# Three small operations move between GpSimd and VectorE in a fused attention and RWKV kernel, and the call order is renewed

## The chip, the cores and the metric

The kernel runs on the 8 cores of one Trainium2 chip. A core has TensorE (PE for matmuls, PEld for its weight loads), VectorE (DVE), ScalarE (ACT), GpSimd (POOL) and SyncE (SP). Each engine works off its own list of instructions in order; semaphores tie the lists together. The metric is the device time of one execution in microseconds, taken on the slowest of the 8 cores. Two groups of four sequences fall to each core, and no core waits for another.

## The reference

The input has 64 sequences of 64 tokens and 256 channels. First comes a cross attention (32 query heads, 8 key and value heads of 8 channels, softmax, output product, residual, layer norm), then an RWKV layer: layer norm, token shift, five mixes of each token with the one ahead of it, products for r, k, v, g and the decay w, a recurrence over the 64 tokens for each head, a norm over each head's 8 channels, a gate, an output product and a gated feed-forward part. What the change touches, shortened:

```python
g = silu(x5[:, :, 4] @ Wg.T)                       # g / (1 + exp(-g))
def step(s, rkvw):                                 # s: 8 x 8 for each head
    a = k_t[..., None] * v_t[..., None, :]
    out = einsum('bhk,bhkd->bhd', r_t, u * a + s)
    return a + w_t[..., None] * s, out
att = ((att - mean) * rsqrt(var + EPS)) * gn_w + gn_b
x = x + att * g @ Wo.T
```

The term r, u, a is a bonus of the current token: the sum over a head of r times u times k, times v.

## The kernel before, in words

Everything is fp32. A core holds two groups of 4 sequences (256 tokens), called 0 and 1 by the first argument `i` of each helper; the second argument is a sequence, a pair of state rows (`d`, 0 to 3) or a half of the tokens (`m`, 0 or 1). Most tiles are 128 partitions by 512 columns (two halves of the channels by 256 tokens), a token half is 128x256.

The whole work is a few dozen helpers on each engine (lines 270 to 1180), each of which waits for constant semaphore values and issues one to a few instructions. At the end of every engine's part stands the list of its calls, written out by hand. There are no loops and no queue other than these lists, so the order of the lists sets what runs beside what. The attention of the groups comes first (`qk`, `softmax`, `expo`, `tr`, `pt_ev`, `pv`), then `wo`, layer norms, the mixes (`w2mm`, `mixes`, `add_x`), the products (`v1mm`, `k1mm`, `r1mm`, `gmm`), the recurrence, and the output stage with the feed-forward part.

The recurrence: for each pair `d` of value channels `vrep` spreads v over the partitions by a matmul into PSUM, `outer` (DVE, L743, 128x1008) multiplies by k, `scan` (DVE, L752, two instructions of 128x512) runs over the tokens, and `receivep` (POOL, L1163, 128x1024) multiplies by r, for the last pair of group 1 `receive` on DVE (L757). `acc` on PE sums over the heads' k channels.

The gate: `ge` (ACT, L1011) writes exp(-g) into the tile `gg`, `gatep` (POOL, L1151) adds one and clips, `gatef` (ACT) inverts by log and exp, `ggate` (DVE, L732) multiplies with g. `gatew` (ACT) makes two tiles of it: `ggb` with the bias of the head norm, and `gg` with its weight. After the norm of the heads `xhgf` (DVE) multiplies by `gg` and `gate` (DVE, L770) by the reciprocal deviation. The output product `wo1` adds to the same PSUM columns into which `wob` has put the product of `ggb` with the same weights; that is how the bias gets in. `res2` (DVE, L774) adds the residual.

The bonus: `rk1f` (POOL, L1156) makes r times k, `rukmm` (PE) sums it over a head with u as weights, `bonusf` (DVE, L737) multiplies by v, and `acc` adds to that.

## Time and profile before

| what | value |
|---|---|
| median of 3 timed runs | 126.12 us (125.99 to 126.27) |
| profiled execution | 126.58 us; its slowest core spans 124.8 us |
| the cores' spans | 122.9 to 124.8 us |
| busy on the slowest core | PE 113.8 us (91%), DVE 94.8 (76%), ACT 78.2 (63%), POOL 58.9 (47%) |

A busy share is a mean over stages of different kinds, and PE's also holds matmuls that stand in its pipeline. The page belongs to core 4, the slowest of the profiled execution. The views of the trace can be asked for any core; all times in them count from the start of that core's span. An instruction's row gives its start and duration; an idle time before it and what ended that stand in brackets where there was some. In PE's rows one matmul call of 256 columns counts as two passes.

### The profile page before, as it was taken

Reading aid. Unit: us, or ns where it says so; the run is one execution under the profiler, and the core shown is the slowest. Engines: PE = TensorE matmul, PEld = TensorE weight load, DVE = VectorE, ACT = ScalarE, POOL = GpSimd, SP = SyncE. Lnnn points to the kernel's source line nnn. Section 1 sums busy time; section 2 is a strip of 40 time slices with the busy share of each in tenths; the row PEclk is TensorE's granted clock in tenths of the full one; section 3 lists DMA queues with packets and bytes.
Section 4 is the critical chain, followed back from the end, with each engine's and each line's share of the span. In section 5 each row is a group of like instructions: output and inputs, shape, how many; then the busy total and the mean of one; then the engine's idle time right before and its main releaser. Section 6 shows DMA issues by size and latency. Waiting matters only on the chain.

```text
span 124.8 us, 2427 instructions; the slowest of 8 cores (122.9 to 124.8 us)
## 1 busy us (share of the span) xinstructions
PE 113.8 (91%) x874; PEld 76.5 (61%) x874; DVE 94.8 (76%) x188; ACT 78.2 (63%) x198; POOL 58.9 (47%) x66
## 2 busy tenths in 40 slices
...
DMA packets 3484, 6.73 MB, mean 54 GB/s; under 512 B 1040, under 2 KB 1936, under 8 KB 3216
## 3 DMA queue, kind: packets, MB, share of 16 engines
...
q14 instruction: 5, 0.04, 0.1%
...
## 4 chain that ended last, share of the span: by engine, by line
PE 37%; DVE 29%; POOL 9%; ACT 9%; DMA 6%; issue 6%; ACTq 1%; DVEq 0%; POOLq 0%
PE bank L283 33%; DMA cst<-consts 6%; POOL wide L1163 6%; DVE wide L752 4%; DVE mx L631 4%; DVE wide L635 3%; DVE wide L743 3%; DVE stat L654 3%; PE bank L346 2%; POOL small L1151 2%; DVE mid L694 1%; DVE mid L682 1%; DVE mid L788 1%; DVE mid L774 1%; POOL mid L1179 1%
## 5 line engine op out<-in xcount | busy, mean ns | idle before, releaser
L283 PE MATMUL bank<-mid,w_sb 128*128 128x256 f32 (+3 forms) x160 | 28.7, 370 | 2.7 <-issue 0.8
L283 PEld LDWEIGHTS bank<-mid,w_sb 128*128 128x128 f32 (+2 forms) x160 | 21.8, 190 | 10.3 <-issue 4.7
L1181 POOL TENSOR_TENSOR mid<-mid,xn 128x512 f32<-128x512 f32 x8 | 9.8, 1235 | 26.0 <-DVE mid L720 25.7
L752 DVE TENSOR_TENSOR_SCAN wide<-bank,wide 128x512 f32<-128x512 f32 x16 | 18.5, 1205 | 0.3
L1163 POOL TENSOR_TENSOR wide<-small,wide 128x1024 f32<-128x1024 f32 x7 | 16.3, 2360 | 0.7 <-DVE wide L752 0.7
L283 PE MATMUL bank<-wide 128*128 128x512 f32 x32 | 16.0, 608 | 0.6 <-ACT wide L860 0.5
L283 PE MATMUL bank<-w_sb,mid 128*128 128x256 f32 x64 | 15.6, 384 | 0.4 <-DVE mid L770 0.3
L283 PEld LDWEIGHTS bank<-w_sb,mid 128*128 128x128 f32 x64 | 11.6, 190 | 3.1 <-ACT mid L961 0.8
L631 DVE TENSOR_REDUCE mx<-bank 128x8 f32<-128x512 f32 x16 | 10.9, 684 | 3.2 <-PE bank L283 3.1
L743 DVE TENSOR_TENSOR wide<-small,bank 128x1008 f32<-128x1008 f32 x8 | 9.5, 1190 | 4.4 <-PE bank L283 4.4
L635 DVE TENSOR_TENSOR wide<-bank,mx 128x512 f32<-128x512 f32 x16 | 11.1, 691 | 1.1
L866 ACT ACTIVATE wide<-wide 128x512 f32<-128x512 f32 x16 | 9.6, 628 | 2.9 <-DVE wide L635 2.9
L1146 POOL TENSOR_TENSOR mid<-mid 128x256 f32<-128x256 f32 x3 | 2.2, 727 | 19.0 <-DVE mid L801 18.8
L872 ACT COPY wide<-bank 128x512 f32<-128x512 f32 x16 | 9.2, 580 | 2.4 <-PE bank L346 2.2
L283 PE MATMUL bank<-small,cst 32*128 32x512 f32 x32 | 8.9, 633 | 1.8 <-DVE wide L743 1.8
L346 PEld LDWEIGHTS bank<-cst,wide 128*128 128x128 f32 x64 | 7.3, 141 | 4.6 <-issue 4.4
L1075 POOL TENSOR_TENSOR wide<-small,cst 128x512 f32<-128x512 f32 x6 | 6.6, 1116 | 7.1 <-DMA cst<-consts 7.1
L346 PE MATMUL bank<-cst,wide 128*128 128x128 f32 x64 | 9.8, 279 | 0.0
L283 PE MATMUL bank<-wide,cst 128*32 128x128 f32 (+1 forms) x160 | 8.8, 338 | 0.0
L283 PEld LDWEIGHTS bank<-wide 128*128 128x128 f32 x32 | 5.1, 190 | 4.7 <-issue 2.5
L887 ACT ACTIVATE stat<-stat,eps 128x1 f32<-128x1 f32 x12 | 3.5, 294 | 7.0 <-DVE stat L656 7.0
L283 PE MATMUL bank<-w_sb,small 128*64 128x64 f32 (+1 forms) x80 | 6.6, 266 | 0.0
...
## 6 DMA issues: line engine op xcount, KB each, us to landing
...
```

The lines of the kernel that those rows point to most:

```text
L283: return nc.tensor.matmul(out, lhsT, rhs, start=start, stop=stop, skip_group_check=True)
L346: last = nc.tensor.transpose(T[i]["bank"][2][:, p * P:(p + 1) * P], T[i]["prob"][b % 2][:, at:at + P], C["ident"])
L631: v.tensor_reduce(m, sc, AXX, ALU.max).then_inc(S["mx"], 1)
L635: v.tensor_tensor(t["prob"][b % 2][:, gp * GROUP:(gp + 1) * GROUP].rearrange("p (k s) -> p k s", k=KV), sc, m.unsqueeze(2).broadcast_to([P ...
L654: v.bn_stats(stats(T[i], k, m), tile(src, m)).then_inc(S[done], 1)
L743: v.tensor_tensor(columns(T[i]["a"], d)[:, :, :, 1:L], for_both_columns(T[i]["k1"])[:, :, :, 0:L - 1], columns(T[i]["vrep"][:, :], 0)[:, : ...
L752: v.tensor_tensor_scan(column(T[i]["a"], j), T[i]["bank"][0][:, :], column(T[i]["a"], j), 0.0, ALU.mult, ALU.add).then_inc(S["s"], 1)
L866: s.activation(probs, probs, ACT.Exp).then_inc(S["exp"], 1)
L872: s.copy(T[i]["probT"][b % 2][:, gp * GROUP:(gp + 1) * GROUP], T[i]["bank"][2][:, :]).then_inc(S["pt_ev"], 1)
L1075: g.tensor_tensor(T[i]["kbd"][:, b * GROUP:(b + 1) * GROUP].rearrange("p (k s) -> p k s", k=KV), T[i]["kT"][:, b * L:(b + 1) * L].unsqueez ...
L1163: g.tensor_tensor(a, for_both_columns(T[i]["r1"]), a, ALU.mult).then_inc(S["rsp"], 1)
L1181: g.tensor_tensor(seqs(T[i]["mix"][n]), seqs(T[i]["mix"][n]), now(T[i]["xn1"][:, :]), ALU.add)\
```

## The change

It moves `gatep` of both groups from POOL to DVE (the form of it that DVE uses elsewhere, `one_plus`), and r times k of the second group from POOL to DVE (`rk1d`, with a semaphore of its own; `rk1f(0)` stays on POOL). For the first group the bias of the head norm, times the gate, is no longer put into PSUM by `wob` but added by POOL to the gated tile (`gateb`, between `gate` and `wo1`); `wo1(0, m)` then waits for POOL and opens its PSUM region itself, as `varg(0, m)` does its own. `wob(1, m)` stays. All four call lists are written anew. Left out of the diff are the names of the two new semaphores (`rk1d`, `ygp`) and the attention part of ACT's list.

```diff
--- before.py
+++ after.py
...
@@ -496,7 +496,7 @@
 
             def rukmm(i):
 
-                pe.wait_ge(S["rk1"], i + 1)
+                pe.wait_ge(S["rk1" if i == 0 else "rk1d"], 1)
                 pe.wait_ge(S["s8u"], 2)
                 pe.wait_ge(S["gg"], i + 1)
                 for c in range(2):
@@ -518,7 +518,7 @@
 
             def varg(i, m):
                 pe.wait_ge(S["sqg"], 2 * i + m + 1)
-                mm(of_bank(T[i], 3, m), C["mean8"], tile(T[i]["sq2"], m), False, True).then_inc(S["varg_mm"], 1)
+                mm(of_bank(T[i], 3, m), C["mean8"], tile(T[i]["sq2"], m), i == 0, True).then_inc(S["varg_mm"], 1)
 
             def wob(i, m):
 
@@ -530,10 +530,10 @@
 
             def wo1(i, m):
 
-                pe.wait_ge(S["yg"], 2 * i + m + 1)
+                pe.wait_ge(S["ygp"], m + 1) if i == 0 else pe.wait_ge(S["yg"], m + 3)
                 for c in range(2):
                     last = mm(T[i]["bank"][3 - m][:, E:2 * E], tile(T[i]["xhg"], m)[:, c * P:(c + 1) * P],
-                              W["woo"].rearrange("p (c n) -> p c n", c=2)[:, c, :], False, c == 1)
+                              W["woo"].rearrange("p (c n) -> p c n", c=2)[:, c, :], i == 0 and c == 0, c == 1)
                 last.then_inc(S["wo1_mm"], 1)
 
             def tr2(i, m):
@@ -576,21 +576,21 @@
                     mm(T[i]["bank"][3][:, 0:TOK], T[i]["xgd"][:, 0:P], T[i]["xgd"])
                 pe.wait_ge(S["zeros"], 1)
 
-            warm(0, 5); v_proj(0); k_proj(0); q_proj(0); k_proj(1); qk(0, 0, 0); qk(0, 0, 1); q_proj(1)
-            tr(0, 0, 0); qk(0, 1, 0); qk(0, 1, 1); tr(0, 0, 1); v_proj(1); qk(0, 2, 0); qk(0, 2, 1)
-            tr(0, 1, 0); pv(0, 0); tr(0, 1, 1); qk(0, 3, 0); qk(0, 3, 1); tr(0, 2, 0); qk(1, 0, 0); qk(1, 0, 1)
-            tr(0, 2, 1); pv(0, 1); tr(0, 3, 0); qk(1, 1, 0); qk(1, 1, 1); pv(0, 2); tr(0, 3, 1); tr(1, 0, 0)
-            qk(1, 2, 0); pv(0, 3); qk(1, 2, 1); tr(1, 0, 1); wo(0, 0); wo(0, 1); centerw(0); tr(1, 1, 0)
-            qk(1, 3, 0); tr(1, 1, 1); pv(1, 0); tr1(0, 0); tr(1, 2, 0); qk(1, 3, 1); tr1(0, 1); pv(1, 1)
+            warm(0, 5); k_proj(0); v_proj(0); q_proj(0); k_proj(1); v_proj(1); qk(0, 0, 0); qk(0, 0, 1)
+            q_proj(1); qk(0, 1, 0); tr(0, 0, 0); qk(0, 1, 1); tr(0, 0, 1); qk(0, 2, 0); qk(0, 2, 1)
+            tr(0, 1, 0); pv(0, 0); qk(0, 3, 0); tr(0, 1, 1); qk(0, 3, 1); qk(1, 0, 0); tr(0, 2, 0); pv(0, 1)
+            qk(1, 0, 1); tr(0, 2, 1); qk(1, 1, 0); tr(0, 3, 0); pv(0, 2); qk(1, 1, 1); tr(0, 3, 1); tr(1, 0, 0)
+            qk(1, 2, 0); pv(0, 3); qk(1, 2, 1); tr(1, 0, 1); wo(0, 0); wo(0, 1); tr(1, 1, 0); centerw(0)
+            qk(1, 3, 0); tr(1, 1, 1); pv(1, 0); tr(1, 2, 0); qk(1, 3, 1); tr1(0, 0); tr1(0, 1); pv(1, 1)
             tr(1, 2, 1); w1mm(0); tr(1, 3, 0); pv(1, 2); tr(1, 3, 1); w2mm(0, 0); w2mm(0, 1); w2mm(0, 2)
-            w2mm(0, 3); pv(1, 3); w2mm(0, 4); wo(1, 0); dec1(0); wo(1, 1); v1mm(0); k1mm(0); r1mm(0); tr1(1, 0)
-            dec2(0); tr1(1, 1); vrep(0, 0); w1mm(1); vrep(0, 1); gmm(0); w2mm(1, 0); w2mm(1, 1); w2mm(1, 2)
-            w2mm(1, 3); vrep(0, 2); w2mm(1, 4); v1mm(1); vrep(0, 3); dec1(1); k1mm(1); r1mm(1); dec2(1)
-            vrep(1, 0); rukmm(0); vrep(1, 1); gmm(1); vrep(1, 2); acc(0, 0); acc(0, 1); vrep(1, 3); wob(0, 0)
-            wob(0, 1); varg(0, 0); varg(0, 1); rukmm(1); wob(1, 0); wob(1, 1); wo1(0, 0); acc(1, 0); acc(1, 1)
-            tr2(0, 0); varg(1, 0); wo1(0, 1); varg(1, 1); fkmm(0, 0); wo1(1, 0); wo1(1, 1); tr2(0, 1)
-            frmm(0, 0); fvmm(0, 0); tr2(1, 0); frmm(0, 1); tr2(1, 1); fkmm(0, 1); fkmm(1, 0); frmm(1, 0)
-            frmm(1, 1); fkmm(1, 1); fvmm(0, 1); fvmm(1, 0); fvmm(1, 1)
+            w2mm(0, 3); pv(1, 3); w2mm(0, 4); wo(1, 0); wo(1, 1); dec1(0); v1mm(0); k1mm(0); r1mm(0); tr1(1, 0)
+            tr1(1, 1); dec2(0); vrep(0, 0); w1mm(1); vrep(0, 1); gmm(0); w2mm(1, 0); w2mm(1, 1); w2mm(1, 2)
+            vrep(0, 2); w2mm(1, 3); w2mm(1, 4); v1mm(1); dec1(1); vrep(0, 3); k1mm(1); r1mm(1); dec2(1)
+            vrep(1, 0); rukmm(0); gmm(1); vrep(1, 1); acc(0, 0); vrep(1, 2); acc(0, 1); vrep(1, 3); varg(0, 0)
+            varg(0, 1); rukmm(1); wo1(0, 0); wob(1, 0); wob(1, 1); acc(1, 0); acc(1, 1); tr2(0, 0); varg(1, 0)
+            varg(1, 1); wo1(0, 1); fkmm(0, 0); wo1(1, 0); wo1(1, 1); tr2(0, 1); frmm(0, 0); fvmm(0, 0)
+            tr2(1, 0); tr2(1, 1); frmm(0, 1); fkmm(0, 1); fkmm(1, 0); fkmm(1, 1); frmm(1, 0); frmm(1, 1)
+            fvmm(0, 1); fvmm(1, 0); fvmm(1, 1)
 
         @block.vector
         def _(dve):
@@ -708,6 +708,9 @@
             def decp(i):
                 one_plus(i, "de", T[i]["dec"], "de1")
 
+            def gatep(i):
+                one_plus(i, "ge", T[i]["gg"], "ge1")
+
             def rgatep(i, m):
                 one_plus(2 * i + m, "re", tile(T[i]["rr"], m), "re1")
 
@@ -794,6 +797,11 @@
 
             def mixr(i, m):
                 ffn_mix(i, m, "fmr", T[i]["xr"], "xr")
+
+            def rk1d(i):
+                dve.wait_ge(S["k1"], i + 1)
+                dve.wait_ge(S["r1"], i + 1)
+                v.tensor_tensor(T[i]["rk1"], T[i]["r1"], T[i]["k1"], ALU.mult).then_inc(S["rk1d"], 1)
 
             def rkf(i, m):
                 dve.wait_ge(S["rrc"], 4 * i + 2 * m + 2)
@@ -815,25 +823,25 @@
             v.tensor_scalar(bqs[:, :], vec_sb[:, 0:2], SCALE, None, ALU.mult).then_inc(S["bqs"], 1)
             dve.wait_ge(S["wk_in"], 16)
             dve.wait_ge(S["zeros"], 1)
-            k_ev(0); kbdf(0, 0); v_ev(0); softmax(0, 0, 0); softmax(0, 0, 1); softmax(0, 1, 0)
-            softmax(0, 1, 1); k_ev(1); softmax(0, 2, 0); softmax(0, 2, 1); kbdf(1, 0); o_ev(0, 0)
-            softmax(0, 3, 0); softmax(0, 3, 1); softmax(1, 0, 0); softmax(1, 0, 1); o_ev(0, 1); v_ev(1)
-            softmax(1, 1, 0); softmax(1, 1, 1); o_ev(0, 2); softmax(1, 2, 0); o_ev(0, 3); softmax(1, 2, 1)
-            residual0(0, 0); spread0(0, 0); ugf(0, 0); residual0(0, 1); x0f(0, 0); spread1(0, 0); spread0(0, 1)
-            ugf(0, 1); normal1(0, 0); x0f(0, 1); spread1(0, 1); o_ev(1, 0); normal1(0, 1); softmax(1, 3, 0)
-            softmax(1, 3, 1); shift1(0); o_ev(1, 1); xxxp(0); xxgp(0); o_ev(1, 2); mixes(0, 0); mixes(0, 1)
-            o_ev(1, 3); mixes(0, 2); add_x0(0); residual0(1, 0); spread0(1, 0); decp(0); ugf(1, 0)
-            residual0(1, 1); spread0(1, 1); x0f(1, 0); ugf(1, 1); x0f(1, 1); spread1(1, 0); spread1(1, 1)
-            normal1(1, 0); normal1(1, 1); outer(0, 0); scan(0, 0); xxgp(1); xxxp(1); outer(0, 1); shift1(1)
-            mixes(1, 0); mixes(1, 1); mixes(1, 2); outer(0, 2); ggate(0); scan(0, 1); outer(0, 3); decp(1)
-            scan(0, 2); scan(0, 3); outer(1, 0); bonusf(0); scan(1, 0); outer(1, 1); scan(1, 1); outer(1, 2)
-            ggate(1); scan(1, 2); outer(1, 3); xhgf(0, 0); scan(1, 3); gate(0, 0); bonusf(1); receive(1, 3)
-            res2(0, 0); spread2(0, 0); xhgf(0, 1); normal2(0, 0); gate(0, 1); xhgf(1, 0); xhgf(1, 1)
-            shift2(0, 0); mixk(0, 0); res2(0, 1); gate(1, 0); spread2(0, 1); gate(1, 1); mixr(0, 0)
-            normal2(0, 1); res2(1, 0); spread2(1, 0); res2(1, 1); spread2(1, 1); shift2(0, 1); normal2(1, 0)
-            mixr(0, 1); mixk(0, 1); rgatep(0, 0); normal2(1, 1); shift2(1, 0); mixk(1, 0); mixr(1, 0)
-            shift2(1, 1); rgatep(0, 1); mixr(1, 1); mixk(1, 1); rgatep(1, 0); rgatep(1, 1); rkf(0, 0)
-            rkf(0, 1); rkf(1, 0); rkf(1, 1); outf(1, 1)
+            v_ev(0); k_ev(0); kbdf(0, 0); k_ev(1); kbdf(1, 0); v_ev(1); softmax(0, 0, 0); softmax(0, 0, 1)
+            softmax(0, 1, 0); softmax(0, 1, 1); softmax(0, 2, 0); softmax(0, 2, 1); softmax(0, 3, 0)
+            o_ev(0, 0); softmax(0, 3, 1); softmax(1, 0, 0); o_ev(0, 1); softmax(1, 0, 1); softmax(1, 1, 0)
+            o_ev(0, 2); softmax(1, 1, 1); softmax(1, 2, 0); o_ev(0, 3); softmax(1, 2, 1); residual0(0, 0)
+            spread0(0, 0); residual0(0, 1); spread0(0, 1); ugf(0, 0); ugf(0, 1); x0f(0, 0); spread1(0, 0)
+            x0f(0, 1); spread1(0, 1); normal1(0, 0); o_ev(1, 0); normal1(0, 1); softmax(1, 3, 0)
+            softmax(1, 3, 1); o_ev(1, 1); xxgp(0); xxxp(0); shift1(0); o_ev(1, 2); mixes(0, 0); mixes(0, 1)
+            add_x0(0); o_ev(1, 3); mixes(0, 2); residual0(1, 0); spread0(1, 0); residual0(1, 1); spread0(1, 1)
+            decp(0); ugf(1, 0); ugf(1, 1); x0f(1, 0); spread1(1, 0); x0f(1, 1); spread1(1, 1); normal1(1, 0)
+            normal1(1, 1); outer(0, 0); scan(0, 0); xxgp(1); xxxp(1); outer(0, 1); shift1(1); gatep(0)
+            mixes(1, 0); mixes(1, 1); outer(0, 2); mixes(1, 2); scan(0, 1); decp(1); ggate(0); outer(0, 3)
+            scan(0, 2); scan(0, 3); outer(1, 0); bonusf(0); scan(1, 0); outer(1, 1); scan(1, 1); gatep(1)
+            outer(1, 2); scan(1, 2); ggate(1); rk1d(1); outer(1, 3); xhgf(0, 0); gate(0, 0); scan(1, 3)
+            bonusf(1); res2(0, 0); receive(1, 3); spread2(0, 0); xhgf(0, 1); normal2(0, 0); gate(0, 1)
+            xhgf(1, 0); xhgf(1, 1); shift2(0, 0); mixk(0, 0); res2(0, 1); gate(1, 0); spread2(0, 1); gate(1, 1)
+            mixr(0, 0); normal2(0, 1); res2(1, 0); spread2(1, 0); res2(1, 1); spread2(1, 1); shift2(0, 1)
+            normal2(1, 0); normal2(1, 1); mixr(0, 1); mixk(0, 1); rgatep(0, 0); shift2(1, 0); mixk(1, 0)
+            shift2(1, 1); mixk(1, 1); rgatep(0, 1); mixr(1, 0); mixr(1, 1); rkf(0, 0); rgatep(1, 0)
+            rgatep(1, 1); rkf(0, 1); rkf(1, 0); rkf(1, 1); outf(1, 1)
 
         @block.scalar
         def _(act):
@@ -1040,22 +1048,22 @@
             s.preload_act_table_set("natural_log_exp_and_others")
             act.wait_ge(S["bqs"], 1)
             act.wait_ge(S["ready"], 1)
...
-            pt_ev(1, 2, 1); expo(1, 3, 1); xxxe(0); xxge(0); pt_ev(1, 3, 0); xxxf(0); rcpf(1, 2)
-            pt_ev(1, 3, 1); xxgf(0); rcpf(1, 3); mixb(0, 3); mixb(0, 4); dece(0); rsqrt0(1, 0); decf(0)
-            rsqrt0(1, 1); v1f(0); k1f(0); rsqrt1(1, 0); rsqrt1(1, 1); r1f(0); xn1f(1, 0); xn1f(1, 1); wf(0)
-            xxxe(1); xxge(1); xxxf(1); ge(0); xxgf(1); mixb(1, 3); gatef(0); dece(1); v1f(1); mixb(1, 4)
-            decf(1); k1f(1); r1f(1); wf(1); ge(1); gatef(1); gatew(0); squareg(0, 0); squareg(0, 1); gatew(1)
-            rsqrtg(0, 0); rsqrtg(0, 1); rsqrt2(0, 0); squareg(1, 0); squareg(1, 1); xn2f(0, 0); rsqrtg(1, 0)
-            rsqrtg(1, 1); rsqrt2(0, 1); kkf(0, 0); xn2f(0, 1); rsqrt2(1, 0); rsqrt2(1, 1); rexp(0, 0)
-            xn2f(1, 0); rgatef(0, 0); xn2f(1, 1); rexp(0, 1); kkf(0, 1); rgatef(0, 1); kkf(1, 0); rexp(1, 0)
-            rexp(1, 1); kkf(1, 1); rgatef(1, 0); rgatef(1, 1)
...
+            expo(1, 3, 1); xxge(0); xxxe(0); pt_ev(1, 3, 0); xxxf(0); rcpf(1, 2); pt_ev(1, 3, 1); xxgf(0)
+            rcpf(1, 3); mixb(0, 3); mixb(0, 4); dece(0); rsqrt0(1, 0); decf(0); v1f(0); rsqrt0(1, 1)
+            rsqrt1(1, 0); k1f(0); rsqrt1(1, 1); r1f(0); xn1f(1, 0); xn1f(1, 1); wf(0); xxge(1); xxxe(1)
+            xxxf(1); ge(0); xxgf(1); gatef(0); mixb(1, 3); mixb(1, 4); v1f(1); dece(1); decf(1); r1f(1); k1f(1)
+            wf(1); ge(1); gatew(0); gatef(1); squareg(0, 0); squareg(0, 1); rsqrtg(0, 0); rsqrtg(0, 1)
+            gatew(1); rsqrt2(0, 0); squareg(1, 0); squareg(1, 1); xn2f(0, 0); rsqrtg(1, 0); rsqrtg(1, 1)
+            rsqrt2(0, 1); kkf(0, 0); xn2f(0, 1); rsqrt2(1, 0); rsqrt2(1, 1); rexp(0, 0); xn2f(1, 0); xn2f(1, 1)
+            rexp(0, 1); rgatef(0, 0); kkf(0, 1); kkf(1, 0); rgatef(0, 1); rexp(1, 0); kkf(1, 1); rexp(1, 1)
+            rgatef(1, 0); rgatef(1, 1)
 
         @block.gpsimd
         def _(pool):
@@ -1141,14 +1149,15 @@
                     g.tensor_tensor(s8u[:, c * P:(c + 1) * P], C["sum8"], V("u", c).broadcast_to([P, P]), ALU.mult)\
                         .then_inc(S["s8u"], 1)
 
+            def gateb(i, m):
+                pool.wait_ge(S["yg"], 2 * i + m + 1)
+                y = tile(T[i]["xhg"], m)
+                g.tensor_tensor(two(y), two(y), of_tile(T[i]["ggb"], m), ALU.add).then_inc(S["ygp"], 1)
+
             def outp(i, m):
                 pool.wait_ge(S["rk"], 2 * i + m + 1)
                 g.tensor_tensor(tile(T[i]["res"], m), tile(T[i]["rr"], m), tile(T[i]["x2"], m), ALU.add)\
                     .then_inc(S["outp"], 1)
-
-            def gatep(i):
-                pool.wait_ge(S["ge"], i + 1)
-                g.tensor_scalar(T[i]["gg"], T[i]["gg"], 1.0, LN_MAX, ALU.add, ALU.min).then_inc(S["ge1"], 1)
 
             def rk1f(i):
                 pool.wait_ge(S["k1"], i + 1)
@@ -1191,12 +1200,12 @@
             last.then_inc(S["zeros"], 1)
             pool.wait_ge(S["ready"], 1)
             pool.wait_ge(S["cst_in"], 16)
-            kbdg(0, 1); kbdg(0, 2); xbf(0); kbdg(0, 3); row2f(0); meanf(0); xbf(1); row1f(0); w1fold(0)
-            meanf(1); kbdg(1, 1); kbdg(1, 2); kbdg(1, 3); add_x(0, 1); add_x(0, 2); add_x(0, 3); row1f(1)
-            e0f(0); e0f(1); restf(0); rk1f(0); s8uf(0); restf(1); row2f(1); add_x(0, 4); receivep(0, 0)
-            gatep(0); add_x1(1); add_x(1, 1); add_x(1, 2); add_x(1, 3); add_x(1, 4); receivep(0, 1)
-            receivep(0, 2); receivep(0, 3); gatep(1); rk1f(1); receivep(1, 0); receivep(1, 1); receivep(1, 2)
-            outp(0, 0); outp(0, 1); outp(1, 0)
+            kbdg(0, 1); kbdg(0, 2); kbdg(0, 3); kbdg(1, 1); xbf(0); row1f(0); xbf(1); s8uf(0); kbdg(1, 2)
+            kbdg(1, 3); w1fold(0); meanf(0); add_x(0, 1); add_x(0, 2); row1f(1); add_x(0, 3); restf(0); e0f(0)
+            rk1f(0); add_x(0, 4); receivep(0, 0); meanf(1); restf(1); add_x1(1); add_x(1, 1); add_x(1, 2)
+            e0f(1); add_x(1, 3); add_x(1, 4); receivep(0, 1); receivep(0, 2); receivep(0, 3); receivep(1, 0)
+            receivep(1, 1); gateb(0, 0); row2f(0); row2f(1); receivep(1, 2); gateb(0, 1); outp(0, 0)
+            outp(0, 1); outp(1, 0)
 
 
 def kernel(**inputs):
```

## Rows read from the trace of the kernel before

**Rows 1.** The cores, each with its span and mean granted clock

```profile
core 4: 124.8 us, clock 0.986
core 6: 123.8 us, clock 1.000
```

**Rows 2.** Timeline of PE, core 4, around v1mm(1): start, us, engine, line, operation, count, idle before

```profile
74.26 3.65 PE L283 MATMUL bank<-mid,w_sb 128*128 128x256 f32 x8 [0.80 <-issue]
```

**Rows 3.** The same view, core 6: the wob calls of the first group

```profile
94.54 1.99 PE L283 MATMUL bank<-w_sb,mid 128*128 128x256 f32 x8
```

**Rows 4.** The page's chain that ended last, by engine

```profile
PE 37%; DVE 29%; POOL 9%; ACT 9%; DMA 6%; issue 6%; ACTq 1%; DVEq 0%; POOLq 0%
```

**Rows 5.** Timeline of PE, core 6: first scores, v_proj(1), tr1(0,1)

```profile
11.90 2.07 PE L283 MATMUL bank<-wide 128*128 128x512 f32 x4 [0.39 <-ACT wide L860]
18.22 1.15 PE L283 MATMUL bank<-w_sb,small 128*64 128x64 f32 x32
...
44.23 0.44 PE L383 MATMUL bank<-cst,mid 128*128 128x128 f32 x2 [0.31 <-DVE mid L682]
```

**Rows 6.** Timeline of DVE, core 6, from the first outer product

```profile
65.15 1.20 DVE L743 TENSOR_TENSOR wide<-small,bank 128x1008 f32<-128x1008 f32 x1 [2.23 <-PE bank L283]
66.48 2.34 DVE L752 TENSOR_TENSOR_SCAN wide<-bank,wide 128x512 f32<-128x512 f32 x2
...
84.72 1.20 DVE L743 TENSOR_TENSOR wide<-small,bank 128x1008 f32<-128x1008 f32 x1 [0.58 <-PE bank L283]
...
92.25 1.18 DVE L743 TENSOR_TENSOR wide<-small,bank 128x1008 f32<-128x1008 f32 x1
93.34 0.68 DVE L732 TENSOR_TENSOR small<-small,bank 128x512 f32<-128x512 f32 x1
...
100.18 0.69 DVE L737 TENSOR_TENSOR bank<-bank,small 128x512 f32<-128x512 f32 x1
100.78 1.22 DVE L757 TENSOR_TENSOR wide<-small,wide 128x1024 f32<-128x1024 f32 x1
```

**Rows 7.** Busy time by stretch, core 6: length, then each engine (instructions), clock, DMA, GB/s

```profile
65.00:84.20 19.20, 17.45 (x122) 11.65 (x120) 18.75 (x23) 11.43 (x31) 17.72 (x15) 1.00 0.00 0
84.70:102.40 17.70, 15.58 (x80) 8.85 (x84) 17.52 (x20) 7.88 (x18) 15.04 (x8) 1.00 0.01 2
```

**Rows 8.** Timeline of POOL, core 6: copy, three r multiplies, addition of 128x256

```profile
65.59 0.21 POOL L1068 TENSOR_TENSOR xn<-restr,ones 128x8 f32<-128x8 f32 x1
...
92.87 7.02 POOL L1163 TENSOR_TENSOR wide<-small,wide 128x1024 f32<-128x1024 f32 x3
...
118.25 0.72 POOL L1146 TENSOR_TENSOR mid<-mid 128x256 f32<-128x256 f32 x1 [18.35 <-DVE mid L801]
```

**Rows 9.** Timeline of DVE, core 6: add_x0, residual0, two ugf, rgatep

```profile
55.22 0.68 DVE L727 TENSOR_TENSOR mid<-mid,xn 128x512 f32<-128x512 f32 x1
55.81 0.42 DVE L648 TENSOR_TENSOR mid<-bank,xb 128x256 f32<-128x256 f32 x1
...
56.95 1.50 DVE L671 SCALAR_TENSOR_TENSOR mid<-mid,stat,rowv_sb 128x256 f32<-128x256 f32 x1
...
59.76 0.48 DVE L671 SCALAR_TENSOR_TENSOR mid<-mid,stat,rowv_sb 128x256 f32<-128x256 f32 x1
...
112.47 0.29 DVE L700 TENSOR_SCALAR mid<-mid 128x256 f32<-128x256 f32 x1
```

**Rows 10.** Timeline of DVE, core 6: two softmaxes, k_ev(1), kbdf(1,0), v_ev(1)

```profile
13.04 0.69 DVE L631 TENSOR_REDUCE mx<-bank 128x8 f32<-128x512 f32 x1 [1.37 <-PE bank L283]
...
14.37 0.68 DVE L631 TENSOR_REDUCE mx<-bank 128x8 f32<-128x512 f32 x1
...
19.69 0.47 DVE L601 TENSOR_SCALAR small<-bank,vec_sb 64x256 f32<-64x256 f32 x1
...
23.26 1.23 DVE L610 TENSOR_TENSOR wide<-small,cst 128x512 f32<-128x512 f32 x1
...
30.24 0.59 DVE L622 TENSOR_TENSOR small<-bank,w_sb 64x128 f32<-64x128 f32 x2
```

18 lines of the change are left out of this document (9 added, 9 removed).

## The prediction

> **What bounds the kernel now.** I read the spans of the cores first. The profiled core, 4, is the slowest at 124.8 us, with a mean granted clock of 0.986 [rows 1]; the execution took 126.58, so 1.78 lie around the span. Why it is last the timeline of PE shows: v1mm(1) takes 3.65 us for 8 passes [rows 2], where 8 passes of the same width take 1.99 on core 6 [rows 3]. Core 6 was granted the upper level (2.4 GHz) throughout and spans 123.8 [rows 1]; I follow everything else on it. 123.8 + 1.78 is 125.58, the median of the timed runs 126.12, so those runs lie half a microsecond above an undisturbed core. I add the change to the median.
>
> The chain of waits gives PE 37%, DVE 29%, POOL 9% [rows 4]: no engine holds throughout, so I went on stage by stage. Up to the first outer product PE is nearly back to back. It idles 0.39 before the first score and 0.31 before tr1(0,1) [rows 5], and before the mixes of the first group, in two waits that keep their neighbours in the new order. Then DVE waits 2.23 for PE, and its first outer product starts at 65.15 [rows 6]. From there DVE is the bound: busy 18.75 us of 19.2, then 17.52 of 17.7 [rows 7]; its one long wait is 0.58, for PE [rows 6]. POOL is busy too (15.04 of 17.7 [rows 7]), most of it with r multiplies of 128x1024, of which three in a row take 7.02 [rows 8]. The reader is to see that a microsecond added to DVE between 65 and 102 is a microsecond of the kernel, and that one taken from POOL there is only worth something where DVE or PE waits for POOL. From about 104 on PE is nearly back to back again, to the end.
>
> **The change, part by part.**
>
> *One plus exp on DVE (gatep, twice).* DVE shows no tensor_scalar of 128x512. One of 128x256 takes 0.29, and DVE's instructions start up to 0.09 before the last one's end (0.68 against 55.81 - 55.22 = 0.59) [rows 9], so it moves DVE on by 0.20; a two-input 128x512 by 0.59. Between these ends I take 0.35, nearer to the same operation of half the width. Two: 0.70.
>
> *r times k of the second group on DVE (rk1d).* Shape and operand kinds of the 0.59 row: 0.60. Together 1.30, bounds 0.8 (0.2 + 0.2 + 0.4) and 1.8. All of it stands between 65 and 102 on a busy DVE.
>
> *What POOL loses* (two gatep, one product). On core 6 no DVE instruction of that stretch waits for POOL, so 0; if it pays anywhere, it is in the 0.58 that DVE waits for PE, counted next.
>
> *dec1(1) ahead of vrep(0,3), the last mix of the second group ahead of ACT's decay exp, add_x1(1) no longer behind gatep.* These bring r1mm(1) and vrep(1,0) forward, while DVE comes 0.35 later by gatep(0): the 0.58 goes, -0.58. Bounds -0.58 and 0: vrep(1,0) also waits for k1's copy, now called after r1's.
>
> *Neighbours on DVE.* scan(1,2) now stands right behind outer(1,2), whose product it reads. Such a pair takes 1.33 from start to start (65.15 to 66.48), an outer product before something else 1.09 (92.25 to 93.34) [rows 6]: +0.22. gate(0,0) right behind xhgf(0,0), +0.10 by the same cause; res2(0,0) ahead of receive(1,3) spares bn_stats that wait, -0.10. Sum +0.22, bounds 0 and 0.4.
>
> *First group's bias on POOL, its wob matmuls gone.* PE loses 1.99 [rows 3], ended at 96.53; what DVE next takes from PE is bonusf(1)'s operand at 100.18 [rows 6]. Worth 0, bound -0.3. The added wait (gate, POOL, wo1): an addition of 128x256 takes POOL 0.72 [rows 8], wo1(0,0) half of 1.99, and DVE needs the product only after scan(1,3) (2.3 for its two instructions: 2.34 less some overlap) and bonusf(1) (0.60, 100.18 to 100.78 [rows 6]): 1.7 under 2.9, hidden; without that cover it costs the 0.72. For the second tile two varg of PE stand in between: 0.
>
> But gateb(0,0) also stands ahead of receivep(1,2) in POOL's queue, with two copies of 0.21. POOL, done with receivep(1,1), waits for gate(0,0); then 0.72 + 0.42 + 2.34 (a third of 7.02) [rows 8] make 3.5 from the gate to the end of receivep(1,2). DVE reaches its own receive(1,3) after scan(1,3), bonusf(1) and res2(0,0), 2.3 + 0.6 + 0.3 = 3.2 behind the gate. Both read two SBUF tensors. What follows a row shows: ugf(1,0) took 1.50 beside a POOL multiply, ugf(1,1) 0.48 without one [rows 9]; the first stood until POOL's instruction was over. So +0.30, bounds 0 and 1.02 (what that row lost).
>
> By a rule of the Trainium skill (SBUF — State Buffer, section Who interferes with whom) a DVE instruction with two SBUF inputs or in a two-port mode, and a GpSimd instruction that reads SBUF, exclude each other for the whole instruction, whichever starts first. The trace agrees (1.50 against 0.48). By that rule gatep(1) and rk1d(1) are exposed as well, which makes a rival below.
>
> For gatep's price, the skill (VectorE: DVE Perf Modes, section The TRN2 errata) has 58 cycles plus half the columns for a one-source fp32 operation on SBUF; an estimate by it is 0.33 us, and by it the sum would be 0.04 less.
>
> *Head.* PE has the same calls ahead of vrep(0,0), so only its idle can go. v_proj(1) (1.15 [rows 5]) now fills the 0.39 before the first score; o_ev(1,0) and normal1(0,0) fill the DVE wait behind the 0.31. New: the fourth score is called ahead of a transpose and needs a subtraction that comes one softmax (1.33, 13.04 to 14.37 [rows 10]) after the last, while PE has one score (half of 2.07 [rows 5]) between: 0.3 idle. -0.70 + 0.30 = -0.40. Bounds: -2.1 (first rival) and +1.0, if decp(0), now behind spread0(1,1), meets a POOL addition before ugf(1,0) meets the next, 1.02 more with nothing to hide it.
>
> *Tail.* The same calls from tr2(0,0) on, reordered: 0, bounds -0.3 and +0.3, a wait like the 0.31 of the head.
>
> Sum: -0.40 + 1.30 - 0.58 + 0.22 + 0.30 = +0.84. On the median: 126.12 + 0.84 = 126.96, forecast 127.0. On the profiled execution 126.58 + 0.84 = 127.4, less up to 0.35 where core 4's late PE makes room for gatep(0).
>
> **Rivals.**
>
> *Head paced by DVE (faster, 125.3).* k_ev(1), kbdf(1,0) and v_ev(1) took 0.47, 1.23 and 0.59 amid the softmaxes [rows 10]; now they run before the first score, where DVE idles. Less the overlap, 2.1. If DVE and not PE paces the attention, the head gains 2.1 instead of 0.40: 126.12 - 2.1 + 1.24 = 125.3. For it: softmaxes stand back to back. Against it: PE does so more. It decides from a head gain of 1.24 on.
>
> *Equal (126.1).* The head gains halfway between, 1.25, against the 1.24 of the rest.
>
> *Half clock (127.8).* Without wob(0), with rukmm(1) behind rk1d and wo1(0,0) behind POOL, PE idles about 2.0 + 0.6 + 0.7 more before acc(1,0). Core 4 fell to the lower level after idling 0.80 before v1mm(1) [rows 2]. If wo1(0,0), wob(1) and the first acc (some 3.5 us) run at that level and half of what they lose stays hidden, +0.9. Against it: core 6 keeps its clock over the same call.
>
> *More blocks (128.9).* gatep(1) and rk1d(1) each meet a running r multiply, two more of 1.02: 126.96 + 2.04 = 129.0, say 128.9. It is what the lock rule of the SBUF page, cited above, would do here. Against it: rk1d runs while POOL waits for gate(0,0), and gatep(1) comes as scan(1,1) ends, for which receivep(1,1) waits too.
>
> **How the numbers follow.** DVE-bound, 127.0: 0.48 (its own range 126.4 to 127.7); half clock 0.12; more blocks 0.06; equal 0.14; head paced by DVE 0.20. A measurement of this kernel can tell about 0.2%, 0.25 us. Slower: 0.48 + 0.12 + 0.06 = 0.66; same 0.14; faster 0.20. The range 125.4 to 128.3 leaves out the blocks (0.06) and half of the faster case (0.10).
>
> **What would show it.** In the profile after: a tensor_scalar of 128x512 on DVE near 0.4 us. The stretch from the first outer product's start to the end of receive(1,3), 36.85 now (65.15 to 100.78 + 1.22 [rows 6]), longer by 1.30 - 0.58 + 0.32 + 0.30 and the 0.34 of res2(0,0) inside it: 38.5. That product 0.4 earlier, against a common landing of the constants ahead of the first score. receive(1,3) at about 1.5 instead of 1.22. The forecast is wrong if the first outer product starts over 1.2 earlier, or if DVE's stretch isn't longer.

## The result

The changed kernel took 130.37 us (median of 4 runs; 129.45, 129.69 and 131.05, and one of 143.1, in which the cores of one die show clocks of 0.80 to 0.90 and which the ratio leaves out, as the ratios and times of all runs below leave out such runs). Before took 126.19 beside it: ratio 1.0305, 95% interval 1.024 to 1.037. The forecast was 127.0 with 128.3 as its upper end: the direction was right, the size missed by some 3 us. The profiled execution took 131.05 us and its slowest core, 2, spans 129.3, so 1.75 lie around the span.

The cores, span and granted clock (before: [rows 1]):

```profile
core 2: 129.3 us, clock 0.947
core 3: 126.6 us, clock 0.960
...
core 5: 125.5 us, clock 0.986
```

Not one core but all eight now lie between 0.947 and 0.986; before, six had 1.000. The page of core 2, granted clock in 40 slices of the span, and the chain that ended last (before: [rows 4]):

```profile
PEclk9997799999999999999999999999995559999999
...
PE 43%; DVE 35%; issue 7%; DMA 6%; ACT 5%; SPq 1%; POOL 1%; DVEq 0%
```

The three 5s are a stretch near 100 us at the lower level (1.2 of 2.4 GHz); the 7s early on are core 2's alone. PE's share of the chain rose from 37% to 43%, as much as DVE's, from 29% to 35%: a change that only loads DVE should raise DVE's alone. Core 3 falls only in that stretch. Timeline of PE there: start, duration, engine, line, operation, count, idle before:

```profile
89.76 1.13 PE L283 MATMUL bank<-small,cst 32*128 32x512 f32 x4 [0.52 <-DVE wide L746]
...
93.66 2.08 PE L283 MATMUL bank<-small,cst 32*128 32x512 f32 x4 [1.78 <-DVE wide L746]
95.67 2.08 PE L283 MATMUL bank<-mid,cst 128*128 128x256 f32 x4
97.54 1.91 PE L283 MATMUL bank<-small,s8u 128*128 128x256 f32 x4
100.09 4.68 PE L283 MATMUL bank<-w_sb,mid 128*128 128x256 f32 x12 [0.64 <-POOL mid L1155]
104.70 1.92 PE L283 MATMUL bank<-wide,cst 128*32 128x512 f32 x16
```

Before, on core 6, the last vrep and acc(1,*):

```profile
93.48 1.13 PE L283 MATMUL bank<-small,cst 32*128 32x512 f32 x4 [0.58 <-DVE wide L743]
...
101.38 1.92 PE L283 MATMUL bank<-wide,cst 128*32 128x512 f32 x16
```

Behind the idle of 1.78, 0.58 before, the last vrep takes 2.08, where the vrep ahead of it took 1.13. (On cores 0 and 5 it still takes 1.13 behind the same 1.78; there the clock falls later.) wo1(0,0) and wob(1,*), the 12 passes of the fifth row, take 4.68, where 8 passes took 1.99 [rows 3]. So acc(1,*), the last row, starts at 104.70. Timeline of DVE, core 3 (before: [rows 6]):

```profile
71.94 0.47 DVE L700 TENSOR_SCALAR small<-small 128x512 f32<-128x512 f32 x1
...
84.59 1.18 DVE L746 TENSOR_TENSOR wide<-small,bank 128x1008 f32<-128x1008 f32 x1
...
92.09 0.40 DVE L700 TENSOR_SCALAR small<-small 128x512 f32<-128x512 f32 x1
...
96.57 0.69 DVE L804 TENSOR_TENSOR small<-small 128x512 f32<-128x512 f32 x1
...
102.54 1.22 DVE L760 TENSOR_TENSOR wide<-small,wide 128x1024 f32<-128x1024 f32 x1
...
107.38 0.76 DVE L766 TENSOR_TENSOR mid<-bank,small 128x256 f32<-128x256 f32 x2 [1.73 <-ACT mid L1023]
```

gatep (0.47, 0.40) and rk1d (0.69) are there, the 0.58 ahead of outer(1,0) is gone, and receive(1,3) is 1.22 long. The row that nobody forecast is the last: DVE waits 1.73 for ACT's square of what acc(1,*) sums, which comes late because PE is slow. Busy time by stretch, core 3, columns as in [rows 7]:

```profile
84.60:102.30 17.70, 14.76 (x53) 7.60 (x53) 17.21 (x21) 7.66 (x18) 12.25 (x8) 0.75 0.00 1
93.60:104.70 11.10, 10.40 (x24) 6.42 (x24) 10.64 (x16) 4.51 (x13) 4.46 (x5) 0.54 0.01 1
```

Over 17.7 us PE is busy for 14.76 at a mean clock of 0.75, before for 15.58 at 1.00 [rows 7]: less work, done slower.

The landing of the weights shifts whole spans by a microsecond between executions. So I split every run at five instructions and take the median over the cores (starts from the timelines; q = q_proj(0), o0 and o1 = the first outer products of the two groups, r = receive(1,3), t = tr2(0,0), end = outf(1,1)):

| kernel | q to o0 | o0 to o1 | o1 to r | r to t | t to end | q to end |
|---|---|---|---|---|---|---|
| before | 56.51 | 19.57 | 16.07 | 3.30 | 17.06 | 112.50 |
| changed | 56.18 | 19.31 | 17.95 | 4.28 | 17.42 | 115.49 |
| changed, PE kept busy (e1) | 56.18 | 19.30 | 17.72 | 3.06 | 17.12 | 113.39 |
| changed, bias back on PE (e2) | 56.18 | 19.31 | 19.51 | 2.83 | 17.11 | 114.96 |
| changed, DVE part back on POOL (e3) | 56.18 | 22.54 | 16.81 | 3.06 | 17.20 | 115.76 |
| DVE part alone (e5) | 56.31 | 19.03 | 19.03 | 3.29 | 17.06 | 114.74 |
| bias part alone (e6) | 56.27 | 19.57 | 16.06 | 3.68 | 17.25 | 112.84 |
| head alone (e7) | 56.12 | 19.57 | 16.06 | 3.30 | 17.07 | 112.12 |
| head and one move (e10) | 56.11 | 19.02 | 16.07 | 3.29 | 17.06 | 111.55 |
| DVE part alone, two calls swapped (e11) | 56.26 | 19.03 | 17.22 | 3.29 | 17.06 | 112.87 |

From q to end the cores of the changed kernel take 114.51 to 116.81; with PE kept busy all eight take 113.36 to 113.53. Of core 2's 116.81, 1.6 lie ahead of o0 (57.80, where the median is 56.18): its PE fell early as well, and the slow stretch is not all that makes it last. The column q to o0 is good to some 0.2: the old head takes 56.51 in the trace of before and 56.26 to 56.31 in e5, e6 and e11, which have the same one.

### The profile page after: what moved, and what is told of

The parts are those of the page before. It is cut to its first block, busy times and chain, and to the rows that moved or that the text cites. A ratio compares the mean times of both kernels' runs of the same rounds, so it can differ in the third digit from the quotient of the medians.

```text
span 129.3 us, 2411 instructions; the slowest of 8 cores (125.5 to 129.3 us)
## 1 busy us (share of the span) xinstructions
PE 116.0 (90%) x866; PEld 77.5 (60%) x866; DVE 96.6 (75%) x191; ACT 78.3 (61%) x198; POOL 55.6 (43%) x65
## 4 chain that ended last, share of the span: by engine, by line
PE 43%; DVE 35%; issue 7%; DMA 6%; ACT 5%; SPq 1%; POOL 1%; DVEq 0%
PE bank L283 38%; DVE wide L755 10%; DVE wide L746 7%; DMA w_sb<-w 6%; PE bank L346 4%; DVE stat L654 2%; DVE mid L723 2%; DVE mid L791 1%; DVE mid L682 1%; ACT wide L880 1%; DVE mid L694 1%; DVE wide L635 1%; DVE mx L631 1%; DVE mid L773 1%; DVE x L677 1%
## 5 line engine op out<-in xcount | busy, mean ns | idle before, releaser
L283 PE MATMUL bank<-mid,w_sb 128*128 128x256 f32 (+3 forms) x160 | 27.2, 358 | 1.8 <-DVE mid L723 0.7
L283 PEld LDWEIGHTS bank<-mid,w_sb 128*128 128x128 f32 (+2 forms) x160 | 21.3, 183 | 8.3 <-issue 3.1
L283 PE MATMUL bank<-wide 128*128 128x512 f32 x32 | 16.7, 612 | 0.1
L283 PE MATMUL bank<-small,cst 32*128 32x512 f32 x32 | 9.4, 664 | 2.6 <-DVE wide L746 2.3
L283 PE MATMUL bank<-small,w_sb 128*128 128x256 f32 (+1 forms) x24 | 7.3, 450 | 2.7 <-DMA w_sb<-w 2.7
L283 PEld LDWEIGHTS bank<-small,w_sb 128*128 128x128 f32 (+1 forms) x24 | 4.3, 191 | 5.2 <-issue 4.7
```

Of the source, the lines that this page charges most:

```text
L283: return nc.tensor.matmul(out, lhsT, rhs, start=start, stop=stop, skip_group_check=True)
```

## The experiments

Theory: the three DVE instructions, the head and the waits do what the sum says, and the rest of the loss is PE at its lower clock. Rivals: all of it is DVE's; all of it is the bias on POOL; the call order costs by itself. The times that each run is compared with are those of before on the same chip: 125.76 for e1 to e4, 125.95 for e5 to e8, 125.96 for e9 to e12.

**e1, extra matmuls in PE's idle.**

```diff
+def fill(n):
+    for _ in range(n):
+        mm(T[0]["bank"][0][:, 0:E], W["wvv"][:, 0:P], W["wvv"][:, 0:E])
-acc(0, 1); vrep(1, 3); varg(0, 0); varg(0, 1); rukmm(1); wo1(0, 0)
+acc(0, 1); fill(3); vrep(1, 3); varg(0, 0); varg(0, 1); fill(2); rukmm(1); fill(3); wo1(0, 0)
```

> The changed kernel with eight extra matmuls of 128x128 by 256 columns (about 0.49 us each, on a PSUM bank that nothing reads): three ahead of the last vrep (PE idled 1.78 there), two ahead of rukmm(1), three ahead of wo1(0,0). No other work is touched. Theory (some 1.5 to 2 us of the loss are PE at the lower clock from the idle of 1.78, or of 1.46 and 1.65, onward): clocks back near 1.00 on all cores, wo1(0,0) near 1.1 instead of 2.07, the DVE wait of 1.72 before xhgf(1,0) nearly gone, time about 128.6. Rival 1 (the loss is DVE's added 1.3 us and its neighbours, the clock is only a symptom that the tail hides): clocks near 1.00 and the time unchanged at 130.4. Rival 2 (the clock falls for something else than PE's idle): clocks stay near 0.96, time 130.4 or more.

126.68 us, ratio 1.0057 (1.0019 to 1.0095) instead of 1.0305: 2.5%, some 3 us, are gone by work that nobody needs. Clocks 0.998 to 1.000. PE, core 3:

```profile
90.89 1.56 PE L283 MATMUL bank<-w_sb 128*128 128x256 f32 x6
92.74 1.13 PE L283 MATMUL bank<-small,cst 32*128 32x512 f32 x4 [0.28 <-DVE wide L750]
...
94.77 1.03 PE L283 MATMUL bank<-w_sb 128*128 128x256 f32 x4
96.39 1.13 PE L283 MATMUL bank<-small,s8u 128*128 128x256 f32 x4 [0.60 <-DVE small L808]
97.36 1.46 PE L283 MATMUL bank<-w_sb 128*128 128x256 f32 x6
99.17 2.86 PE L283 MATMUL bank<-w_sb,mid 128*128 128x256 f32 x12 [0.35 <-POOL mid L1159]
```

The 12 passes of the last row take 2.86 instead of 4.68. DVE on the same core:

```profile
101.39 1.44 DVE L764 TENSOR_TENSOR wide<-small,wide 128x1024 f32<-128x1024 f32 x1
...
104.79 0.76 DVE L770 TENSOR_TENSOR mid<-bank,small 128x256 f32<-128x256 f32 x2
```

The wait of 1.73 is gone. So the theory stands, and it was undersized: it expected 128.6.

**e2, e3, e4, parts of the change undone.** In e2 the bias goes back to PE; in e3 the DVE part goes back to POOL; in e4 both do, which leaves the order.

```diff
-vrep(1, 3); varg(0, 0)                    # e2, e4: PE
+vrep(1, 3); wob(0, 0); wob(0, 1); varg(0, 0)
-gateb(0, 0); row2f(0); row2f(1); receivep(1, 2); gateb(0, 1)   # e2, e4: POOL
+row2f(0); row2f(1); receivep(1, 2)
-receivep(0, 0); meanf(1)                  # e3, e4: POOL; gatep and rk1d leave DVE
+receivep(0, 0); gatep(0); meanf(1)
-receivep(0, 3); receivep(1, 0)
+receivep(0, 3); gatep(1); rk1f(1); receivep(1, 0)
```

> The changed kernel with the first group's bias back on PE (four wob matmuls behind the last vrep, wo1(0) waits for gate alone, no addition on POOL); DVE's three added instructions and the new call order stay. Theory (clock lost because PE lacks wob(0) and waits): PE keeps its clock on most cores, time about 128.0; but the idle of 1.78 ahead of the last vrep stays, and if that alone makes the clock fall, only wo1(0,0)'s wait is better and the time is 129.5. Rival 1 (DVE's added work alone): no change, 130.4. Rival 3 (POOL's addition between gate and wo1 is the loss): wo1(0,0) starts 0.7 earlier, time 129.6 with clocks still 0.96.

> The changed kernel with the two one-plus and the second group's r times k back on POOL (behind receivep(0,0) and receivep(0,3), as before the change); the bias on POOL and the new call order stay. By the theory (two terms: DVE +1.3, clock +1.5 to 2): the DVE term goes, the clock may still fall since wob(0) is still missing: 128.9 with clocks near 0.97. Rival 1 (all of the loss is DVE's): 126.2. A rival in which the clock falls only because DVE's added work delays what PE waits for: 126.0 with clocks near 1.00.

> The new call order alone: the two one-plus and r times k on POOL, the bias by wob(0) on PE, as before the change; the call lists are those of the changed kernel. By the theory the order is worth +0.1 to +1.0 in the head (the first outer product starts later) and -0.58 (the DVE wait before outer(1,0) goes): 125.8 to 126.6, clocks near 1.00. If the order is what costs (the calls acc(0,0) and acc(0,1) now stand ahead of vrep(1,2) and vrep(1,3), so PE idles 1.78 in one piece): over 128, clocks below 0.98.

e2: 128.52 (1.0198), clocks 0.973 to 1.000. e3: 130.75 (1.0368), clocks 0.946 to 0.986. e4: 132.06 (1.0478), clocks 0.960 to 1.000. The time of e2 lies near what I expected, but not for that reason: the three cores that keep 1.000 are hardly faster than the rest (q to end 114.93 to 114.98, median of all 114.96), and rk1d takes 2.48 on core 3 instead of 0.69, which makes o1 to r 19.51 (e5 below). e3 missed by 1.9, and the first case of e4 by 5.5; the second case of e4, over 128, gave the number but not the place. What grew is o0 to o1, 22.54 in e3 instead of 19.31, and e4 has the same list on POOL there. PE, core 4 of e3:

```profile
75.23 4.80 PE L283 MATMUL bank<-mid,w_sb 128*128 128x256 f32 x16 [2.27 <-issue]
79.96 2.08 PE L283 MATMUL bank<-small,cst 32*128 32x512 f32 x4
```

and POOL there:

```profile
70.16 2.35 POOL L1156 TENSOR_SCALAR small<-small 128x512 f32<-128x512 f32 x1
...
73.95 1.18 POOL L1174 TENSOR_TENSOR mid<-mid,xn 128x512 f32<-128x512 f32 x1
```

With gatep on POOL, and the small operations that the new list has behind it, add_x1 comes at 73.95, PE waits 2.27 for v1mm(1), and on this core the lower level begins there: the vrep behind takes 2.08. On core 1 PE waits 2.26 as well but keeps its level there (2.55 for the 16 passes that take 4.80 here), and o0 to o1 is 20.93. So of the 3.2 that e3 loses in this stretch, 1.6 come from POOL's late add_x1 and the rest from the clock: in the new list that is what gatep(0) on POOL costs. The part that e3 undoes on DVE shows in the next stretch, which all eight cores run alike: o1 to r is 16.81, 0.91 less than with PE kept busy (17.72), where the prediction put gatep(1) and rk1d at 0.95.

**e5, e6, e7, one part each, put into the kernel before.** e5 has gatep and rk1d on DVE, e6 the bias on POOL (behind the last receivep), e7 the changed lists up to the first outer product.

```diff
-shift1(1); mixes(1, 0)                             # e5: DVE; POOL's gatep and rk1f(1) go
+shift1(1); gatep(0); mixes(1, 0)
-scan(1, 1); outer(1, 2); ggate(1); scan(1, 2); outer(1, 3)
+scan(1, 1); gatep(1); outer(1, 2); scan(1, 2); ggate(1); rk1d(1); outer(1, 3)
-vrep(1, 3); wob(0, 0); wob(0, 1); varg(0, 0)      # e6: PE
+vrep(1, 3); varg(0, 0)
-receivep(1, 2); outp(0, 0)                         # e6: POOL
+receivep(1, 2); gateb(0, 0); gateb(0, 1); outp(0, 0)
```

> The kernel before with the DVE part alone: the two one-plus and the second group's r times k on DVE (gatep(0) behind shift1(1), gatep(1) behind scan(1,1), ggate(1) and rk1d(1) behind scan(1,2), as in the changed kernel), the bias by wob(0), the old order elsewhere. Theory A (the three instructions cost their own length, 0.40 + 0.40 + 0.60, and PE keeps its clock since wob(0) and the acc calls stand as before): +1.4, 127.2. Theory B (without the bias addition in front of it, POOL's third r multiply of the second group starts as scan(1,2) ends and rk1d stands behind it on the shared port, as in the run with the bias back on PE, where rk1d took 2.48): rk1d about 2.5 long and +3.2, 129. If PE's later work makes the clock fall here too: another 1 to 3, 130 or more.

> The kernel before with the bias part alone: wob(0) gone, its sum added by POOL behind the last r multiply (gateb(0,0), gateb(0,1) behind receivep(1,2)); DVE's work and the order elsewhere as before. Theory (the clock falls because PE lacks wob(0) and wo1(0,0) waits longer): granted clock 0.96 to 0.98 on most cores, wo1(0,0) and acc(1,*) at the lower level, 127.5. Rival (the bias move is free, the clock of the changed kernel fell because of the order of acc and vrep): clocks 1.00, 125.8 to 126.3.

> The kernel before with the changed kernel's call lists up to the first outer product (attention, token shift, first group's projections) and the old lists behind it; nothing else. From q_proj(0) on, the changed kernel reached its first outer product 56.2 after q_proj(0), before 56.5: the head should be worth -0.3 to -0.45, time 125.4. Rival (the head's reordering loses what the later start of q_proj(0) shows, 8.8 against 8.3): no gain, 125.8 to 126.2.

e5: 128.19 (1.0168, 1.0127 to 1.0208), clocks 0.998 to 1.000. That is the mechanism of theory B, rk1d at 2.49 and o1 to r 2.96 longer; the time is 0.8 under its 129, as the wait ahead of outer(1,0) went (o0 to o1 0.54 shorter). DVE, core 3:

```profile
95.39 0.66 DVE L735 TENSOR_TENSOR small<-small,bank 128x512 f32<-128x512 f32 x1
95.97 2.49 DVE L804 TENSOR_TENSOR small<-small 128x512 f32<-128x512 f32 x1
```

and POOL:

```profile
95.56 2.35 POOL L1166 TENSOR_TENSOR wide<-small,wide 128x1024 f32<-128x1024 f32 x1 [1.44 <-DVE wide L755]
```

POOL's multiply ends at 97.91, rk1d at 98.46, 0.55 behind it: it had to let it pass. In the changed kernel gateb(0,0) stands in POOL's list ahead of that multiply and waits for DVE, so it starts only when rk1d is through: there rk1d takes 0.69. e6: 126.43 (1.0041), clocks 0.996 to 1.000, as its rival had it. PE, core 3 of e6:

```profile
96.38 1.97 PE L283 MATMUL bank<-w_sb,mid 128*128 128x256 f32 x8 [0.47 <-DVE wide L742]
99.98 1.13 PE L283 MATMUL bank<-w_sb,mid 128*128 128x256 f32 x4 [1.64 <-POOL mid L1146]
```

wo1(0,0) idles 1.64 and runs at full speed: neither the missing wob(0) nor such a wait brings the clock down by itself. e7: 125.49 (0.9965, 0.9927 to 1.0002); on the split -0.38, as expected, of which some 0.2 may be the one trace of before (above).

**e8, dec1(1) earlier, on top of the head.**

```diff
-v1mm(1); vrep(0, 3); dec1(1)
+v1mm(1); dec1(1); vrep(0, 3)      # and two extra matmuls inside v1mm(1), ahead of its wait for POOL
```

> As the head alone, with dec1(1) ahead of vrep(0,3), and with two extra matmuls of 128x128 by 256 columns ahead of v1mm(1), where PE idled 0.80 before and one core lost its clock. If the 0.58 that DVE waits for PE ahead of outer(1,0) goes by the earlier dec1(1): 124.8 to 125.0. If vrep(1,0) is held by something else (k1's copy behind ACT's decay exp): 125.4, as the head alone. If the extra matmuls push v1mm(1) behind and DVE with it: 125.9 or more.

126.03 (0.9989, 0.9961 to 1.0018): nothing gained. On core 3 v1mm(1) starts 9.71 behind o0, 9.76 before (core 6), so the two extra matmuls hold nothing up; vrep(0,3), now behind dec1(1), starts 12.22 behind o0 instead of 11.65. o0 to o1 is 20.14, 0.57 longer: outer(0,3) waits 0.23, and decp(1), now beside a multiply of POOL (78.56 to 79.83), takes 1.14 on core 3 instead of 0.26.

**e9 and e12, one idle of the changed kernel taken away.** e9 puts PE's calls between rukmm(0) and varg(0,0) back in their old order; e12 keeps only the first three extra matmuls of e1.

```diff
-gmm(1); vrep(1, 1); acc(0, 0); vrep(1, 2); acc(0, 1); vrep(1, 3)     # e9
+vrep(1, 1); gmm(1); vrep(1, 2); acc(0, 0); acc(0, 1); vrep(1, 3)
-acc(0, 1); vrep(1, 3)                                                 # e12
+acc(0, 1); fill(3); vrep(1, 3)
```

> The changed kernel with PE's calls between rukmm(0) and varg(0,0) in the old order (vrep(1,1), gmm(1), vrep(1,2), acc(0,0), acc(0,1), vrep(1,3)); nothing else. PE has the same work in the stretch, only its idle is cut otherwise: two acc calls no longer stand between the vreps, so the one idle of 1.78 ahead of vrep(1,3) becomes pieces of at most 0.9, as before. Theory A (one long idle brings the clock down): clocks 1.00, time 126.7 as with the extra matmuls. Theory B (the idle of the whole stretch 89 to 100 does it, since PE lacks wob(0) and rukmm(1) and wo1(0,0) come late): clocks still below 0.98 on most cores, 128.5 or more.

> The changed kernel with the three extra matmuls ahead of the last vrep alone; the two places ahead of rukmm(1) and wo1(0,0) stay empty. If the idle of 1.78 alone brings the clock down: clocks 1.00, 126.7. If the idles of 1.46 and 1.65 that follow count by themselves (three cores fell only after them): the clock falls on some or all cores behind 95, and the time is between, 127.5 to 129.

e9: 128.85 (1.0218); e12: 129.02 (1.0211). In each, one core kept its clock (1.000 and 0.999) and seven had 0.969 to 0.987: theory B of e9, the second case of e12. e9 has both cases side by side. PE, core 0, which fell:

```profile
96.76 1.13 PE L283 MATMUL bank<-small,s8u 128*128 128x256 f32 x4 [1.46 <-DVE small L803]
99.54 5.49 PE L283 MATMUL bank<-w_sb,mid 128*128 128x256 f32 x12 [1.65 <-POOL mid L1154]
```

and core 4, which did not:

```profile
96.40 1.13 PE L283 MATMUL bank<-small,s8u 128*128 128x256 f32 x4 [1.46 <-DVE small L803]
99.18 2.86 PE L283 MATMUL bank<-w_sb,mid 128*128 128x256 f32 x12 [1.65 <-POOL mid L1154]
```

The same calls, the same two idles, 5.49 against 2.86. From q to end core 4 takes 113.41 and core 0 115.99, so the fall costs 2.6 us here.

**e11, two neighbours on DVE swapped in e5.**

```diff
-scan(1, 2); ggate(1); rk1d(1); outer(1, 3)
+scan(1, 2); rk1d(1); ggate(1); outer(1, 3)
```

> The DVE part alone with two neighbours on DVE swapped: rk1d(1) directly behind scan(1,2), ggate(1) behind it. POOL's third r multiply waits for the end of that scan. If the lock goes to whoever starts first, rk1d takes 0.69 instead of 2.49 and the multiply stands behind it for some 0.6: the time falls by 1.7, to 126.5 where before has 126.0. If POOL wins the port all the same: rk1d stays at 2.5 and the time at 128.2.

126.46 (1.0032, 1.0005 to 1.0058), 1.7 us less than e5 by a swap. DVE, core 0:

```profile
95.06 0.67 DVE L804 TENSOR_TENSOR small<-small 128x512 f32<-128x512 f32 x1
```

POOL there:

```profile
95.22 2.73 POOL L1166 TENSOR_TENSOR wide<-small,wide 128x1024 f32<-128x1024 f32 x1 [1.45 <-DVE wide L755]
```

Now POOL's multiply is the one that is held (2.73 for 2.35), and nobody waits for it.

**e10, the head and one of the three moves.**

```diff
+shift1(1); gatepd(0); mixes(1, 0)        # DVE, into e7
-receivep(0, 0); gatep(0); add_x1(1)      # POOL
+receivep(0, 0); add_x1(1)
```

> The kernel before with the new head (as in the run of the head alone) and one of the change's three moves: the first group's one-plus on DVE behind shift1(1); the second one-plus, r times k and the bias stay as before. In the run of the DVE part alone outer(1,0) came 0.55 earlier against outer(0,0) than before, since POOL without gatep(0) starts add_x1(1) 0.75 earlier and the wait of 0.58 goes. Head -0.44 and this -0.55: 125.0 where before has 126.0, ratio 0.992. If the wait that goes is replaced by another on POOL or ACT: 125.5, ratio 0.996.

124.96 us, ratio 0.9899 (0.9858 to 0.9939): faster than both kernels. DVE, core 3:

```profile
71.13 0.42 DVE L699 TENSOR_SCALAR small<-small 128x512 f32<-128x512 f32 x1
...
83.50 1.20 DVE L745 TENSOR_TENSOR wide<-small,bank 128x1008 f32<-128x1008 f32 x1
```

outer(1,0) no longer waits (0.58 before [rows 6]), and o0 to o1 is 0.55 shorter.

## Why the prediction was wrong

**The failed step** is the rival "half clock": its chance (0.12), its size (+0.9) and the argument against it, that core 6 keeps its clock over the same call. That core's PE idled less in the stretch (from 85 to 101 none of its idles is above 0.89; core 0 of the changed kernel has 1.78, 1.46 and 1.65 there), so its record did not bear on the new order. The sum itself put nothing for the clock. The rival named the idle rightly (wob(0) gone, rukmm(1) behind rk1d, wo1(0,0) behind POOL) but left out the new order of acc and vrep, which makes the 1.78. Its term was mis-sized in length: it assumed some 3.5 us at the lower level, and by the mean clocks it was 10 us on core 3 ((1 - 0.960) x 126.6 x 2), and 3.5 only on core 5. That half of the loss stays hidden was about right: of what PE lost, (1 - clock) x span, a third (core 4, 1.6 of 5.1) to two thirds (core 0, 2.6 of 3.9) comes out behind o0. There the cores take 1.1 (core 5) to 2.6 (core 0) longer than with PE kept busy, 1.8 in the median, and the metric takes the slowest of eight.

**The sum without the clock held.** It said +0.84; with PE kept busy q to end grows by 0.89, and the timed runs by 0.7 (0.2 to 1.2). Behind o0, where the head does not count, it said +1.24, and 1.20 came (57.20 against 56.00, columns added). By its terms:
- head -0.40: -0.33, and -0.39 alone (e7), against the trace of before; against the old head of e5, e6 and e11 only -0.1 to -0.2, so its size stays open;
- gatep(0) +0.35 and the wait -0.58, together -0.23: o0 to o1 is 0.26 shorter in the changed kernel;
- gatep(1), rk1d, the neighbours and res2(0,0) inside the stretch, 0.35 + 0.60 + 0.32 + 0.34 = 1.61: o1 to r grows by 1.65 (e1);
- r to t, with receive(1,3) +0.30, res2(0,0) no longer in it (-0.34) and the wait of bn_stats gone (-0.10), together -0.14: -0.24 (e1). Of that receive(1,3) is 1.44 against 1.22, so +0.22, in e1. In the changed kernel res2(0,0) waited for the slow wo1, receive came as POOL's multiply ended (102.67), and the term is absent;
- tail 0: +0.06 (e1).

The stretch from the first outer product to the end of receive(1,3), forecast as 38.5, takes 38.48 in the changed kernel (19.31 + 17.95 + 1.22), in part by luck: the term of receive(1,3) is absent, and a wait of 0.23 for the slow wo1 (o1 to r 17.95 against 17.72) stands in its place. None of the signs of being wrong that the prediction named came, as none of them looked at PE's clock.

That the wait of 0.58 goes was right, but its causes were counted together. e5 shows it going with dec1(1) where it was: POOL without gatep(0) starts add_x1(1) earlier. In the old order of that stretch it is worth 0.54 even with gatep(0) on DVE (e5, e10), in the new one the two make 0.26. e8 shows that dec1(1) earlier does not buy it.

**The bias on POOL** was taken as hidden. Alone, behind the last r multiply, it costs 0.34 on q to end (e6), and 0.56 behind o0, where its edit lies; that is within the 0.72 that the prediction named for the case without cover. In the new order, with PE kept busy, the terms above leave nothing for it, but no run parts it there.

**"More blocks"** was set aside because rk1d runs while POOL waits for gate(0,0). That held, and e5 and e11 show what it held off: 1.8 us (o1 to r 19.03 and 17.22). The Trainium skill (SBUF — State Buffer, Who interferes with whom) has the order of issue, not the shape, decide who blocks; the trace agrees, 2.49 in one order and 0.67 in the other.

**What stays open** is which pattern of idle decides. The 1.78 alone is not needed (e9, e12), the missing wob(0) alone is not enough (e6), and the same idles let one core fall and another not (e9, and e3 ahead of v1mm(1)).
